# First phase's pipeline in three stages in place of eight, and a head's inverses moved to the next head but one

**Trace summary.** How to read it: one execution, slowest core, us unless ns; L and a number is a source line. 1 busy time by engine, 2 the same in 40 slices (tenths; PEclk the granted TensorE clock), 3 DMA queues, 4 the chain that set the end, 5 groups by cost and what they waited for, 6 DMA issues and landing times. The chain is left out here.

```text
span 687.5 us, 15551 instructions; the slowest of 8 cores (681.5 to 687.5 us)
## 1 busy us (share of the span) xinstructions
PE 639.0 (93%) x4680; PEld 400.4 (58%) x4680; DVE 496.6 (72%) x719; ACT 374.4 (54%) x701; POOL 529.8 (77%) x311
## 2 busy tenths in 40 slices
PE   0789999989999999999999999999999999999875
PEld 0367777768756555555555555555555555455642
DVE  3897678648957778778687787786876867557684
ACT  2564434321157667666676676666766767765222
POOL 1977777916679999999999999898898988921245
PEclk9999999999979999999999999999999999999995
DMA  8910324465570230321302303203023000000012
GB/s 236 304 46 0 123 93 145 173 173 161 176 169 13 60 78 2 78 57 23 79 13 67 79 2 77 60 22 78 19 62 79 2 9 10 3 9 10 0 46 78
DMA packets 24336, 50.10 MB, mean 73 GB/s; under 512 B 4960, under 2 KB 7520, under 8 KB 22816
## 3 DMA queue, kind: packets, MB, share of 16 engines
q1 hardware_dynamic: 24256, 49.11, 25.7%
HBM read 31.79 MB, written 14.68 MB: 68 GB/s over the span
## 5 line engine op out<-in xcount | busy, mean ns | idle before, releaser
L215 DVE TENSOR_REDUCE maxima<-banks 128x1 f32<-128x1024 f32 x234 | 277.3, 1208 | 100.5 <-PE banks L172 100.4
L915 ACT ACTIVATE p_exponentials<-banks 128x512 f32<-128x512 f32 x512 | 277.3, 595 | 131.5 <-PE banks L973 131.0
L950 POOL TENSOR_TENSOR p_exp_sums<-p_exp_sums,p_exponentials 128x1024 f32<-128x1024 f32 x120 | 282.4, 2385 | 1.5 <-ACT p_exponentials L915 0.6
L981 PE MATMUL banks<-p_exponentials,v 128*32 128x256 f32 x2048 | 137.7, 387 | 0.0
L981 PEld LDWEIGHTS banks<-p_exponentials,v 128*32 128x32 f32 x2048 | 53.8, 109 | 68.2 <-issue 46.3
L973 PE MATMUL banks<-rows_of_head 98*128 98x512 f32 x256 | 89.0, 430 | 2.4 <-DVE p_ones L825 2.4
L950 POOL TENSOR_TENSOR p_exp_sums<-p_exponentials 128x1024 f32<-128x1024 f32 x30 | 70.8, 2381 | 25.8 <-ACT p_exponentials L915 25.8
L973 PE MATMUL banks<-p_q_rows,p_k_rows 98*128 98x512 f32 x256 | 87.4, 423 | 1.8 <-ACT p_exponentials L915 1.8
L172 PE MATMUL banks<-p_k_rows,p_q_rows 96*128 96x512 f32 x256 | 72.8, 399 | 0.0
L973 PEld LDWEIGHTS banks<-rows_of_head 98*128 98x128 f32 x256 | 44.6, 194 | 35.1 <-issue 29.4
L973 PEld LDWEIGHTS banks<-p_q_rows,p_k_rows 98*128 98x128 f32 x256 | 43.3, 189 | 35.4 <-issue 30.2
(11 more groups left out here) (132 smaller groups left out, 818.3 us busy)
## 6 DMA issues: line engine op xcount, KB each, us to landing
p_k_rows<-scratch_k SPq DMA_DIRECT2D x24, 256.0 KB, 4.5
rows_of_head<-scratch_k SPq DMA_DIRECT2D x21, 256.0 KB, 4.7
scratch_k<-p_rotated_hi SPq DMA_DIRECT2D x8, 512.0 KB, 3.3
scratch_k<-p_rotated_then_lo SPq DMA_DIRECT2D x8, 512.0 KB, 4.5
p_cos_sin_cos<-in_rope SPq DMA_DIRECT2D x4, 768.0 KB, 9.9
rows_of_head<-scratch_q SPq DMA_DIRECT2D x24, 128.0 KB, 4.7
p_q_rows<-scratch_q SPq DMA_DIRECT2D x24, 128.0 KB, 4.7
x<-in_x SPq DMA_DIRECT2D x8, 256.0 KB, 11.9
```

The costliest lines, as they stand in the source:

```text
L215: dve.tensor_reduce(mx[:, h % 2, r // 2, r % 2:r % 2 + 1], scores, AX.XY, ALU.max).then_inc(used, 1)
L915: act.activation(ex[:, kt % RING, c * 512:(c + 1) * 512], p_b[:, half % E_BANKS, :], ACT.Exp, scale=SCALE).then_inc(exp_done, 1)
L950: pool.tensor_tensor(dst, first, ex[:, k % RING, :], ALU.add).then_inc(added, 1)
L981: mm = pe.matmul(p_o[c * HD:(c + 1) * HD, :], v_all[:, kt, h * HD:(h + 1) * HD], ex[:, kt % RING, c * QC:(c + 1) * QC], start=(kt == 0), s ...
```

**Starting point.**

- median of 3 runs: 690.97 us (688.53 to 691.85)
- profiled execution: time, span of its slowest core: 689.33 us, 687.5 us
- spans of the 8 cores: 681.5 to 687.5 us
- busy: TensorE, VectorE, ScalarE, GpSimd: 639.0, 496.6, 374.4, 529.8 us
- TensorE busy in 0 to 20, 20 to 40, 40 to 60 us: 2.87, 14.85, 19.04 us
- TensorE busy in 60 to 100, 200 to 500 us: 40.00, 299.98 us
- VectorE busy in 25 to 30, 30 to 35, 35 to 40 us: 4.90, 4.83, 4.97 us
- DMA share in 15 to 20, 20 to 25, 25 to 30, 30 to 35, 35 to 40 us: 1.02, 1.03, 0.92, 0.98, 0.27
- first score matmul of phase 2: 190.33 us

**Computes.**

```python
# x (4, 2048, 512); Wq, Wk, Wv, Wo (512, 512); ffn weight (512, 512) int8; 16 heads of 32
x = x + 0.5 * _L0_ffn_ref(_layernorm(x), ffn_weight_q, ffn_weight_scale, ffn_bias)
x = x + _L0_attn_ref(_layernorm(x), Wq, bq, Wk, bk, Wv, bv, Wo, bo)
x = x + 0.5 * _L0_ffn_ref(_layernorm(x), ffn_weight_q, ffn_weight_scale, ffn_bias)

def _xqm(x2d, weight_q, weight_scale):          # the product inside _L0_ffn_ref
    amax = jnp.max(jnp.abs(x2d), axis=-1, keepdims=True)
    x_scale = jnp.maximum(amax, 1e-6) / 127.0
    x_q = jnp.clip(jnp.round(x2d / x_scale), -128, 127).astype(jnp.int8)
    return (x_q @ weight_q.T).astype(jnp.float32) * x_scale * weight_scale
# attention: q = x@Wq.T+bq, k, v alike; rotary on q and k;
# softmax(q k^T / sqrt(32)) v over all 2048 keys of the batch; then @ Wo.T + bo
```

**Patch.** In phase 1 a tile now takes three stages: step t normalises, quantises and transposes tile t, does the feed-forward products, scaling and second statistics of tile t-1, and the second norm, its transposes and low parts of tile t-2. Projections follow at once: v of tile t-2 in step t, q and k from step 6. The loads are in another order, the weights' pieces are split in other steps, the bias is halved by ScalarE, and TensorE turns a tile's quantised rows between the second and the last four matmuls of the step's last unit. In phase 2 the sums of head h-2 are inverted during head h, in two pieces of 128 columns, behind the maxima of key tiles 3 and 4; GpSimd multiplies by them after the fourth of its adds in place of ahead of the first.

```diff
-STAT1, SCALE1, QUANT, XQT, SCALED, STAT2, Y, YT, LO = 1, 2, 2, 3, 4, 5, 6, 6, 7
+QUANTISED, X1, Y = 0, 1, 2
 OWN_CHUNKS, CHUNKS = OWN // CHUNK, SEQ // CHUNK
 LATE_QK = N1 - 2
...
     steps = {}
-    late = LATE_QK + LO + 2
+    late = LATE_QK + Y + 2
     for g in range(N1):
         if has_qk(g):
-            at = late + 2 if g == LATE_QK - TPC + 1 else g + LO + TPC if g < N3 else g + LO + 2
+            at = late + 2 if g == LATE_QK - TPC + 1 else g + Y + TPC if g < N3 else g + Y + 2
             steps.setdefault(at, []).extend([(g, 0), (g, 1)])
     for g in range(N1):
-        at = g + LO + 1 if g < N3 else g + LO + TPC + 1 if g < N3 + 3 else late + 3 + g - N3 - 3
+        at = g + Y if g < N3 else g + Y + TPC + 1 if g < N3 + 3 else late + 3 + g - N3 - 3
         steps.setdefault(at, []).append((g, 2))
+    FIRST_PIECE = (0, 0, 4, 5, 6, 8, 10, 11, 12)
+
     def pieces_in_step(t):
-        return PIECES[2 * (t - 2):2 * (t - 1)] if t in (2, 3) else PIECES[t:t + 1] if t >= 4 else []
+        return PIECES[FIRST_PIECE[t]:FIRST_PIECE[t + 1]] if t + 1 < len(FIRST_PIECE) else []
...
         load_x(0)
+        sp.dma_start(w_int, d["ffn_wT"].bitcast(I8).rearrange("(c p) n -> p c n", p=P)).then_inc(ffn_loaded, 16)
+        sp.dma_start(id_f[:], d["identity"]).then_inc(small_loaded, 16)
+        sp.dma_start(ws[:], d["ffn_scale"]).then_inc(ffn_loaded, 16)
+        sp.dma_start(hb[:], d["ffn_bias"]).then_inc(small_loaded, 16)
         load_x(1)
-        sp.dma_start(id_f[:], d["identity"]).then_inc(small_loaded, 16)
-        sp.dma_start(hb[:], d["ffn_bias"]).then_inc(small_loaded, 16)
-        sp.dma_start(w_int, d["ffn_wT"].bitcast(I8).rearrange("(c p) n -> p c n", p=P)).then_inc(ffn_loaded, 16)
-        sp.dma_start(ws[:], d["ffn_scale"]).then_inc(ffn_loaded, 16)
-        for n in range(3):
-            load_weight(n)
-            load_x(2 + n)
+        load_weight(0)
+        load_x(2)
         sp.dma_start(bqk[:], d["bqk"]).then_inc(bias_loaded, 16)
         sp.dma_start(bv[:], d["bv"]).then_inc(bias_loaded, 16)
-        for g in range(5, N1):
+        load_x(3)
+        load_weight(1)
+        load_x(4)
+        load_rope(0)
+        load_x(5)
+        load_weight(2)
+        load_x(6)
+        load_rope(1)
+        for g in range(7, N1):
             load_x(g)
-            if g < 7:
-                load_rope(g - 5)
...
             def low_parts():
-                if gl is not None:
-                    c, cols = gl // TPC % 2, slice(gl % TPC * P, (gl % TPC + 1) * P)
-                    dve.wait_ge(hi_done, gl + 1)
-                    dve.tensor_tensor(yT_lo[:, c, :, cols], p_y[:, gl % 2, :].rearrange("p (c q) -> p c q", c=KC),
+                if gc is not None:
+                    c, cols = gc // TPC % 2, slice(gc % TPC * P, (gc % TPC + 1) * P)
+                    dve.wait_ge(hi_done, gc + 1)
+                    dve.tensor_tensor(yT_lo[:, c, :, cols], p_y[:, gc % 2, :].rearrange("p (c q) -> p c q", c=KC),
                                       yT_hi[:, c, :, cols], ALU.subtract).then_inc(lo_done, 1)
-            if gs is not None:
-                normalise_and_scale(dve, gs, x_of(gs), xn, sm, scale1, std1, t1,
-                                    (statistics1, products, aggregate1_statistics2, low_parts))
+            if ga is not None:
+                dve.wait_ge(x_loaded[ga], 16)
+                dve.bn_stats(statistic(sm, ga, 0, 6), x_of(ga)).then_inc(stat1, 1)
+                dve.wait_ge(stat1, N_STAT * ga + 1)
+                dve.bn_aggr(statistic(sm, ga, 6, 2), statistic(sm, ga, 0, 6)).then_inc(stat1, 1)
+            if gb is not None:
+                scale_products(dve, gb, p_f[:, gb % 2, :], sm, ws, ft, scale1, ffn, x1_done, ffn_scaled)
+            if ga is not None:
+                normalise_and_scale(dve, ga, x_of(ga), xn, sm, scale1, std1, t1,
+                                    (nothing, low_parts, nothing, nothing))
             else:
-                for work in (statistics1, products, aggregate1_statistics2, low_parts):
-                    work()
-            if gy is not None:
-                dve.wait_ge(std2, gy + 1)
-                dve.reciprocal(statistic(sm, gy, 24), statistic(sm, gy, 23)).then_inc(y_scaled, 1)
-            if g2 is not None:
-                dve.wait_ge(n2, N_STAT * g2 + 1)
-                dve.bn_aggr(statistic(sm, g2, 22, 2), statistic(sm, g2, 16, 6)).then_inc(n2, 1)
+                low_parts()
+            if t == 0:
+                dve.wait_ge(ffn_loaded, 16 * 2)
+                dve.tensor_copy(wf[:], w_int).then_inc(wf_ready, 1)
+            if gb is not None:
+                dve.wait_ge(x1_done, gb + 1)
+                dve.bn_stats(statistic(sm, gb, 16, 6), x_of(gb)).then_inc(n2, 1)
+                dve.wait_ge(n2, N_STAT * gb + 1)
+                dve.bn_aggr(statistic(sm, gb, 22, 2), statistic(sm, gb, 16, 6)).then_inc(n2, 1)
             if len(units) and units[0][1] == 0 and t < LATE:
                 evacuate_rope(units[0][0], 0)
-            if gy is not None:
-                dve.wait_ge(y_scaled, 2 * gy + 1)
-                dve.tensor_scalar(statistic(sm, gy, 25), statistic(sm, gy, 22), statistic(sm, gy, 24), -1.0,
+            if gb is not None:
+                dve.wait_ge(std2, gb + 1)
+                dve.reciprocal(statistic(sm, gb, 24), statistic(sm, gb, 23)).then_inc(y_scaled, 1)
+                dve.wait_ge(y_scaled, 2 * gb + 1)
+                dve.tensor_scalar(statistic(sm, gb, 25), statistic(sm, gb, 22), statistic(sm, gb, 24), -1.0,
                                   ALU.mult, ALU.mult).then_inc(y_scaled, 1)
             for g, n in units:
                 early, later, last = FIRST_BESIDE.get((g, n), ((), (), ()))
...
+            ga, gb, gc = tile(t, QUANTISED), tile(t, X1), tile(t, Y)
+            if gc is not None:
+                wait(act, t2, gc)
+                act.wait_ge(y_scaled, 2 * gc + 2)
+                act.activation(y[:], x_of(gc), ACT.Identity, bias=statistic(sm, gc, 25),
+                               scale=statistic(sm, gc, 24)).then_inc(y_done, 1)
+            if ga is not None:
+                deviation(act, ga, sm, stat1, std1)
+            if t == 0:
+                act.wait_ge(small_loaded, 16 * 2)
+                act.activation(hb[:], hb[:], ACT.Copy, scale=0.5).then_inc(hb_ready, 1)
+            if gc is not None:
+                m, cols = gc // TPC, slice(gc % TPC * P, (gc % TPC + 1) * P)
                 if m >= 2:
                     act.wait_ge(unit, units_of_chunks([m - 2], (0, 1, 2)))
-                act.wait_ge(t2, g + 1)
-                act.activation(yT_hi[:, m % 2, :, cols], p_y[:, g % 2, :].rearrange("p (c q) -> p c q", c=KC),
+                act.wait_ge(t2, gc + 1)
+                act.activation(yT_hi[:, m % 2, :, cols], p_y[:, gc % 2, :].rearrange("p (c q) -> p c q", c=KC),
                                ACT.Copy).then_inc(hi_done, 1)
             for n, c in pieces_in_step(t):
                 act.wait_ge(w_loaded[n], 16)
                 act.activation(w_parts[n][0][:, c], w_raw[n][:, c], ACT.Copy).then_inc(w_hi_done, 1)
+            for g, n in PROJECTIONS.get(t - 1, []):
+                if n == 0:
+                    rope_hi_part(ROTATED.index(g))
+            if ga is not None:
+                quantise(act, ga, xn, sm, scale1, rounded)
+            if gb is not None:
+                act.wait_ge(n2, N_STAT * gb + 2)
+                act.activation(statistic(sm, gb, 23), statistic(sm, gb, 23), ACT.Sqrt, bias=LN_EPS).then_inc(std2, 1)
+            if ga is not None:
+                copy_xqT(act, ga, p_tq[:, ga % 2, :], xqT, t1, ffn, xqT_done)
...
+            if ga is not None:
+                pool.wait_ge(scale1, N_SCALE * ga + 2)
+                pool.tensor_tensor(x_of(ga), x_of(ga), hb[:], ALU.add).then_inc(resid, 1)
+            for n, c in pieces_in_step(t):
+                pool.wait_ge(w_hi_done, KC * n + c + 1)
+                pool.tensor_tensor(w_parts[n][1][:, c], w_raw[n][:, c], w_parts[n][0][:, c],
+                                   ALU.subtract).then_inc(w_split, 1)
...
             for i, (a, w, c) in enumerate(terms):
+                if i == 2 * KC and before_last_terms:
+                    before_last_terms()
...
+            ga, gb, gc = tile(t, QUANTISED), tile(t, X1), tile(t, Y)
             units = list(PROJECTIONS.get(t, []))
-            if gx is not None:
-                wait(pe, xqT_done, gx - 1)
-                transpose_rounded(pe, gx, xn, p_tq[:, gx % 2, :], id_f, rounded, t1)
+            if gb is not None:
+                if gb == 0:
+                    pe.wait_ge(wf_ready, 1)
+                wait(pe, ffn_scaled, gb - 1)
+                ffn_products(pe, gb, xqT, wf, p_f[:, gb % 2, :], xqT_done, ffn)
+            if gc is not None:
+                wait(pe, lo_done, gc - 1)
+                pe.wait_ge(y_done, gc + 1)
+                for c in range(KC):
```

(107 more changed lines are left out.)

**Outcome.** Run time went up by 3.2%.

| | before | after |
|---|---|---|
| median of 4 runs | 691.41 us | 711.22 us (709.93 to 714.97) |
| ratio, 95% interval | | 1.032 (1.0291 to 1.0349) |
| span of the profiled core | 687.5 us | 709.5 us |
| first score matmul of phase 2, over the 8 cores | 189.6 to 191.4 us | 213.6 to 217.2 us |
| copies of the sums, first to last (14 heads) | 383.2 us | 377.3 us |

The medians alone are 2.9% apart.

A forecast was written before the change was run, and what follows sets the result against it. TensorE was taken to bound both phases. From 691.0 us, 5.5 us gained in phase 2 and about 1 us in phase 1 (6 us either way) gave 684.5 us; expected range 676 to 694 us.

The forecast's parts named there:

- work that the prediction knew to be still owed there: Phase 1, when step 6 begins near 50 us: about 4 us of transposes and products still owed.
- 14 heads gain 5 to 6 us: Phase 2: inverses moved into VectorE's idle time ahead of pairs 2 and 3 save about 0.4 us a head.
- The wait for the first quantised tile "mostly stays": Phase 1 start: TensorE's 16.9 us wait mostly stays, since tile, weight and bias loads are wanted as before.
- the first v unit then comes at about 24 us: Phase 1: first v unit at about 24 us in place of 39.02, with less done ahead of it.
- A tile's chain closes on itself in about 7 us: Phase 1, steps 2 to 5: scaling through products takes about 7 us, against some 4.6 us of TensorE work.
- near 50: Phase 1: step 6 begins near 50 us, against 54.31 for the first q unit before.
- The steps with three units, 10 us of TensorE each, hide the chain: Phase 1: 10 us of TensorE work in each three-unit step covers the tile's chain of about 7 us.
- Those with two units run at about 8: Phase 1: two-unit steps hold 7.3 us of TensorE work but run at about 8 us.
- The strongest way to the other side: Phase 1: chain takes 8 to 9 us, loses 12 to 14 us, total about 698; chance of slower 0.16.

**Why the prediction was wrong.**

The main cause of the slowdown, as far as a run shows one by itself, is the order in which VectorE does its work in phase 1, which the shorter pipeline brings with it. The kernel before with its eight stages, and only VectorE's instructions put in the new order, took 706.41 us against 689.16 (ratio 1.024), and its phase 2 began at 207.4 us in the mean of the cores, 16.6 us later than in the kernel before (190.8). With the whole change it begins at 215.7 us, 25 us later, and the kernel took 711.2 us.

The other 8 us are only the difference of these two kernels. It holds the head start of three stages, their waits that close within one step, and other orders of loads, ScalarE and TensorE; no run divides it. And the two kernels do not lose in the same places. From the first q unit to phase 2 it takes 136.2 us in the kernel before, 144.1 with the order alone, and 154.3 with the whole change. About 4 us of these last 18 are work that the prediction knew to be still owed there; the order alone gives 7.8, and the rest stays open. Putting the norm (which centres and scales the rows of a tile) ahead of the scaling of the feed-forward products, or filling TensorE's idle stretches with useless matmuls, gave the changed kernel back 4 to 5 us each, both ahead of the first q unit. The drop of TensorE's clock belongs to its idle stretches and not to three stages alone, as it comes with eight stages and the new order too (0.82 in 55 to 60 us).

- Phase 2: the prediction was that two of a head's pairs are each stretched by 0.21 us behind a narrow inverse, that the wide ones fit into VectorE's idle time beside the multiplying out of the sums, and that 14 heads gain 5 to 6 us. Right: with phase 2 of the change alone 14 heads took 377.4 us in place of 383.2. It left out the last head, where the sums of two heads have to be inverted; the stretch from the last copy of sums to the end took 75.0 to 78.2 us on the eight cores in place of 71.4 to 74.4. As a whole that part gained 3.0 us (0.9956).
- The wait for the first quantised tile "mostly stays", and "the first v unit then comes at about 24 us". Both right: in the first 20 us TensorE waited 15.5 us for rounded rows, and the v unit came at 26.41, against 39.02 before. The head start was real, 12.6 us.
- "A tile's chain closes on itself in about 7 us" in the steps with only a v unit. This step of the prediction failed: they took 10.0 us, so that the first q unit came at 62.5 us and not near 50. The order of VectorE's instructions in the new step, and what it costs, is in no term of the prediction. Three terms were missing, of which the first two come with the order. First, an instruction of VectorE that reads its neighbour's result starts about 0.2 us later than one that does not (0.78 against 0.58 us behind the statistics, 0.26 against 0.07 behind a reciprocal), and the new order puts the steps of one tile side by side. Second, the norm takes 1.51 us in place of 0.53, as the scaling that stands ahead of it releases GpSimd's add, which starts first. Third, the 3.67 us for which TensorE waits put its clock to the lower level: eight matmuls took 3.3 us, and 1.95 with the wait filled. With one stage more and the v units a step later, where VectorE no longer waited for TensorE in these steps, it still needed 7.57 us per tile, where the kernel before needs 4.79.
- "The steps with three units, 10 us of TensorE each, hide the chain": this failed too. They took 11.8 us (86.92 to 98.76), and 10.1 in the kernel before. VectorE came so late to the first rotary products of a step that TensorE waited 1.4 to 1.8 us for a free bank, four times, 6.4 us in all. "Those with two units run at about 8": 8.6.
- The strongest way to the other side was named rightly, a chain longer than 7 us wherever it shows, but priced at 8 to 9 us a step and 698 us; it was 10 us and 711.

On the norm the Trainium skill, "SBUF — State Buffer", section "Who interferes with whom", says that `tensor_scalar` in a mode with two ports and an instruction of GpSimd exclude each other, and that the one which comes second stands still until the first is done. The rows agree in the main: GpSimd's add ran from 43.87 to 45.13 us, and the norm that began at 43.90 ended at 45.41, 0.28 us behind the add's end, where alone it takes 0.53 us.

On neighbours the Trainium skill, "VectorE: DVE Perf Modes", section "The DRAIN you can't avoid", says of eight chained copies that the semaphore after each cost nothing extra. For instructions that wait for the result of the one just ahead the rows here differ, by some 0.2 us each, and the measurement decides.

**What to carry to other kernels.**

When stages of a software pipeline are merged, write down the new order of each engine's instructions and price it as a sequence: which one now reads the result of its neighbour, and which one is released together with an instruction of GpSimd that it cannot run beside. An eight-stage pipeline may earn a part of its depth by the independent work that it puts between dependent instructions, beside the waits between engines that it hides; so test the order alone, in the old pipeline, before the depth is blamed. Where several waits close within one step, taking one away can give nothing, as another takes its place: v units a step later gave 710.5 us and one stage more 712.0, against 711.2, and only both together gained 5 us.

**What the runs showed of the hardware.**

- A wait of VectorE for its own last instruction costs about 0.2 us even where nothing else is late (0.78 against 0.58 us behind the statistics). As an estimate from these rows, six such pairs and a wait of 0.4 us for ScalarE's root make 1.6 of the 1.8 us of a step that the collision does not explain (7.57 less 4.79 less 1.0).
- An idle stretch of 3.67 us of TensorE was followed by eight matmuls in 3.3 us at a granted clock of 0.66 in the mean, and filling it kept the clock at 1.00. How long the idle stretch was did not decide by itself: in the same kernel 1.78 us were followed by eight matmuls in 3.3 us (clock 0.66 in 70 to 75 us), while 2.14 us in the kernel before left the clock at 1.00. The Trainium skill, "TensorE: Matmul & The Clock Gate", section "What's actually happening", puts it that "the default state is throttled, and activity releases the throttle"; the eight slow matmuls of each such step agree.
- A reciprocal of 128 columns takes 0.94 us and one of 64 columns 0.54 us, so that the same columns in half as many pieces cost 1.88 us in place of 2.17.
